# The first two steps of a pipelined transformer tower: another order of the work on VectorE, ScalarE, GpSimd and TensorE

### What is the reference?

```python
h = L0_tok_ref(x, mask, word_emb, pos_emb, type_emb, gamma, beta)      # gather, add, layernorm
h = h + L0_attn_ref(layernorm(h), wk, wq, wv)    # softmax over one axis of the scores, less the identity, times values
h = h + L0_ffn_ref(layernorm(h), ...)            # 16x16 attention between a token's heads, Wo, then 8 experts mixed by a softmax gate
h = h + L1_attn_ref(layernorm(h), Wq, Wk, Wv, Wo)  # causal attention with rotations
h = h + L1_ffn_ref(layernorm(h), ...)            # each token through the expert of its highest router logit
```

### What was edited?

In step 0 the reciprocal of tile 1's softmax sum (`values_ri(1)`) goes ahead of the row maxima of tile 0; the first attention's residual sum and second normalization of tile 1 go ahead of tile 2's embedding and normalization; ScalarE does tile 1's exponentials and value scaling before the second weight scaling; GpSimd and TensorE follow the same order. In step 1 the reciprocal of tile 3 and the block output of tile 0 go ahead of the embedding of tile 4. TensorE's projections of tile 2 no longer wait for `a_done` (those of tile 1 had no such wait, as the guard `due(t - 1)` is false there).

```diff
--- before.py
+++ after.py
@@ -484,8 +484,8 @@
         def step_0():
             less_values(1)
             positions(3)
+            second_roots(1)
             rstd("a1", 0, 2, 1e-5)
-            second_roots(1)
             rstd("a0", 1, 3, 1e-12)
             with_bias(1)
             less_values(2)
@@ -719,7 +719,8 @@
                 pe.wait_ge(s["wf_s"], 4)
             pe.wait_ge(s["b_xT"], t + 1)
             if due(t - 1):
-                pe.wait_ge(s["a_done"], min(t + 2, B))
+                if t > 2:
+                    pe.wait_ge(s["a_done"], min(t + 2, B))
                 pe.wait_ge(s["b_OT"], t - 1)
                 pe.wait_ge(s["b_x3"], t - 1)
             product(b5[:, D:D + P], kt(w_d), kt(xT0[t % 2]), "b_dn")
@@ -799,8 +800,8 @@
             idle(2, b7)
             maxima_values_T(0)
             pe.wait_ge(s["b_V"], 1)
+            normed_T(1)
             rows_T(2)
-            normed_T(1)
             attention_rows(2)
             attention_scores(2, b6)
 
@@ -1295,12 +1296,12 @@
             down_out(0)
             expert_scale(0)
             attention_rows_out(1)
-            expert_scale(1)
             attention_exp(1, b6)
             attention_values(1)
+            expert_scale(1)
             maxima_values_out(0)
+            normed_T_out(1)
             rows_T_out(2)
-            normed_T_out(1)
             attention_rows_out(2)
             attention_exp(2, b6)
 
@@ -1678,21 +1679,29 @@
             dve.wait_ge(s["a_hv"], z + 1)
             dve.tensor_tensor(h[:, z, :], bank[:, 0:D], h[:, z, :], ALU.add).then_inc(s["a_done"], 1)
 
+        def block_output(u):
+            dve.wait_ge(s["b_Wo"], u + 1)
+            dve.wait_ge(s["b_xb"], u + 1)
+            if due(u - 1):
+                dve.wait_ge(s["n2_ag"], u - 1)
+                dve.wait_ge(s["c_T"], u - 1)
+            dve.tensor_tensor(x3[u % 2], b5[:, D:2 * D], xb[u % 3], ALU.add).then_inc(s["b_x3"], 1)
+
         def step_0():
             projected(0)
             for part in range(3):
                 blocks_of(0, part)
             attention_max(1, b6)
+            values_ri(1)
             row_maxima(0)
-            values_ri(1)
+            attended(1, b6)
+            second_stats(1)
             embedding_normed(2, None)
             dve.wait_ge(s["a_h"], 3)
             stats("a1", h[:, 2, :], 0, 2)
-            attended(1, b6)
-            second_stats(1)
+            second_normed(1)
             embedded(3)
             attention_normed(2)
-            second_normed(1)
             embedding_normed(3, None)
             dve.wait_ge(s["a_h"], 4)
             stats("a1", h[:, 3, :], 1, 3)
@@ -1757,6 +1766,8 @@
                 attention_max(z, b4 if i > 1 else b6)
             if i == 1:
                 embedded(4)
+                values_ri(3)
+                block_output(0)
             if y is not None and i != -1:
                 embedding_normed(y, z if i == -2 else None)
             if y is not None and i < -1:
@@ -1764,7 +1775,7 @@
                 stats("a1", h[:, y, :], y % 2, y)
             if i == -3:
                 value_weights()
-            if z is not None and i > 0:
+            if z is not None and i > 1:
                 values_ri(z)
             if i == -2:
                 attended(0, b6)
@@ -1777,13 +1788,8 @@
                 third_pair(w)
             if i == B:
                 rotations(2, b4)
-            if u is not None:
-                dve.wait_ge(s["b_Wo"], u + 1)
-                dve.wait_ge(s["b_xb"], u + 1)
-                if due(u - 1):
-                    dve.wait_ge(s["n2_ag"], u - 1)
-                    dve.wait_ge(s["c_T"], u - 1)
-                dve.tensor_tensor(x3[u % 2], b5[:, D:2 * D], xb[u % 3], ALU.add).then_inc(s["b_x3"], 1)
+            if u is not None and i != 1:
+                block_output(u)
             if z is not None and i > 0:
                 attended(z, b4 if i > 1 else b6)
             if y is not None and i >= 0:
```

### Where does the old version spend its time?

How to read it: one execution, slowest core, us unless ns; L and a number is a source line. 1 busy time by engine, 2 the same in 40 slices (tenths; PEclk the granted TensorE clock), 3 DMA queues, 4 the chain that set the end, 5 groups by cost and what they waited for, 6 DMA issues and landing times.

```text
span 754.0 us, 16567 instructions
## 1 busy us (share of the span) xinstructions
PE 696.3 (92%) x5983; PEld 477.1 (63%) x5984; DVE 417.3 (55%) x912; ACT 271.9 (36%) x571; POOL 348.4 (46%) x590
## 2 busy tenths in 40 slices
PE   3877999999999999988999999989889999999992
PEld 1555666666666666555766677765457777777771
DVE  2565777777777776565676686663612222222220
ACT  1432444444444444334545555652011111111110
POOL 4635566677555554334544444432024444444431
PEclk9988999999999999999999999999999999999997
DMA  7600000000000000000440377500111111111110
GB/s 192 191 9 9 8 10 8 10 9 14 4 3 1 2 3 1 3 1 1 130 145 16 110 222 220 204 30 30 52 36 45 43 50 43 43 51 42 36 40 7
DMA packets 28053, 39.09 MB, mean 52 GB/s; under 512 B 5645, under 2 KB 21134, under 8 KB 27984
## 3 DMA queue, kind: packets, MB, share of 16 engines
q1 hardware_dynamic: 23088, 27.14, 11.6%
q0 software_dynamic: 4080, 10.23, 4.7%
q10 hardware_dynamic: 816, 0.79, 0.4%
HBM read 31.72 MB, written 7.21 MB: 52 GB/s over the span
## 4 chain that ended last, share of the span: by engine, by line
PE 82%; DVE 5%; ACT 3%; POOL 3%; issue 3%; DMA 2%; SPq 0%; ACTq 0%; POOLq 0%; DVEq 0%
PE PS L678 32%; PE PS L1153 15%; PE PS L1168 8%; PE PS L953 5%; PE PS L672 4%; PE PS L774 2%; PE PS L825 2%; POOL v_all L580 2%; PE PS L959 2%; PE PS L1000 2%; PE PS L863 2%; PE PS L1184 2%; PE PS L730 1%; PE PS L768 1%; PE PS L689 1%
## 5 line engine op out<-in xcount | busy, mean ns | idle before, releaser
L678 PE MATMUL PS<-W 128*128 128x512 f32 (+3 forms) x840 | 232.7, 422 | 12.6 <-DMA W<-in_L_attn_wvT 10.3
L678 PEld LDWEIGHTS PS<-W 128*128 128x128 f32 x840 | 134.0, 197 | 77.0 <-issue 44.8
L1153 PE MATMUL PS<-W,late 128*128 x368 | 116.5, 460 | 1.8 <-DVE late L2014 1.8
L1206 ACT ACTIVATE W<-PS 128x256 f32<-128x256 f32 (+1 forms) x178 | 64.7, 382 | 105.3 <-PE PS L672 48.3
L1153 PEld LDWEIGHTS PS<-W,late 128*128 128x128 f32 x368 | 68.0, 190 | 32.9 <-issue 2.3
L434 POOL TENSOR_SCALAR rs<-mv 128x1 f32<-128x1 f32 x80 | 18.5, 232 | 112.5 <-DVE mv L1509 111.0
L631 POOL DMA_INDIRECT out<-v_all,si x23 | 23.2, 1011 | 80.2 <-DVE v_all L1991 80.2
L452 POOL TENSOR_TENSOR rs<-rs,neghalf 128x1 f32<-128x1 f32 x96 | 54.7, 570 | 8.0
L2006 DVE TENSOR_TENSOR v_all<-PS,v_all 128x704 f32<-128x704 f32 x23 | 20.5, 892 | 57.6 <-PE PS L1153 57.6
L1206 ACT ACTIVATE late<-PS 128x512 f32<-128x512 f32 (+1 forms) x27 | 16.1, 597 | 98.1 <-PE PS L1184 76.6
L573 POOL TENSOR_TENSOR pad<-late 128x256 f32<-128x256 f32 x32 | 22.6, 728 | 54.7 <-DVE late L1844 54.7
(11 more groups left out here) (175 smaller groups left out, 1217.6 us busy)
## 6 DMA issues: line engine op xcount, KB each, us to landing
W<-in_gateT SPq DMA_DIRECT2D x8, 704.0 KB, 4.6
W<-in_upT SPq DMA_DIRECT2D x8, 704.0 KB, 5.9
W<-in_downT SPq DMA_DIRECT2D x8, 448.0 KB, 7.5
W<-in_L_ffn_We SPq DMA_DIRECT2D x8, 256.0 KB, 5.8
h_rows<-h SPq DMA_DIRECT2D x16, 128.0 KB, 1.9
W<-in_downT SPq DMA_DIRECT2D x8, 256.0 KB, 6.4
W<-W SPq DMA_DIRECT2D x64, 2.0 KB
xn_rows<-causal SPq DMA_DIRECT2D x8, 128.0 KB, 1.7
```

The costliest lines, as they stand in the source:

```text
L678: ins = pe.matmul(dst, a, b, start=n == 0, stop=n == len(lhsT) - 1)
L1153: ins = pe.matmul(PS[:, 1 + 2 * half + n, 0:IH], xsT[u][:, k, :], w, start=k == 0, stop=k == KD - 1)
L1206: act.activation(dst, src, ACT.Copy, **k).then_inc(s[sem], 1)
```

### How fast was the old version?

| what | value |
|---|---|
| median of 3 runs | 756.26 us (755.78 to 761.6) |
| the profiled execution: its own time, its span | 755.73 us, 754.0 us |
| PE busy | 696.3 us, 92% of the span |
| DVE, POOL, ACT busy | 417.3, 348.4, 271.9 us |
| PE in the chain that ended last | 82% of the span |
| steps 3 and 4 by the windows 83.0:101.3 and 101.3:119.4 | 18.3 and 18.1 us each, PE busy all of it |
| PE busy in window 38.5:41.4 (step 0) | 0.85 of 2.90 us |
| PE busy in window 64.1:68.2 (end of step 1) | 0.00 of 4.10 us |

### What happened to the run time?

New time over old: 0.9928, so faster.

The changed kernel takes 753.02 us (median of 9 runs, 750.8 to 753.88); the kernel before took 757.82 us, also in 9 runs. The ratio is 0.9928 with a 95% interval of 0.9907 to 0.9949, so 5.5 us less (3.9 to 7.0). Six of the 9 runs of the kernel before lie at 755.78 to 758.26 us and three at 760.42 to 761.6, while the changed kernel has none above 753.88; the profile of the kernel before is of one of the six, so it doesn't show what made the three longer.

The account below looks back on a forecast made before the run. Past the fill TensorE was taken to set the time. Step 1's wait 2.8, the dropped wait 0.1 and the clock 1.5, less 0.5 for step 0, gave 3.9 us saved: 752.3 us, range 749.3 to 756.0 us.

Parts of the forecast that it names:

- TensorE's saving in the fill is kept to the end: Past the fill TensorE sets the time, so what the fill saves on it moves the whole run forward.
- The wait in step 1 falls by 2.8 us: TensorE's 4.15 us wait before tile 3's output product: with the reciprocal earlier, the product starts near 65.4, saving 2.8 us.
- With the block output earlier, the next transposes don't wait: In step 1 the block output also comes earlier, so the next transposes don't wait; no size of its own.
- The clock behind it stays high, at even odds, 1.5 us: After step 1's shorter idle, the granted clock may stay high, recovering about 3.1 us; at even odds, 1.5 us.
- The dropped wait is worth 0.1 us: Removing TensorE's wait for the attention sum of tile 3 before tile 2's projections saves 0.1 us.
- Step 0 loses 0.5 us: In step 0 tile 2's normalized rows come near 45.5 instead of 44.75, so TensorE's attention rows start about 0.5 us later.

### Why the prediction held in its total and missed in one step

The main cause of the measured gain is one wait of TensorE in step 1, and the half clock that it brought about. TensorE stood 4.15 us before the output product of tile 3 and then ran 7.1 us at a granted clock of 0.56; after the change it stands 1.24 us and runs the same window at 1.00. The way from that product to tile 4's fell from 19.65 to 16.47 us, and the wait itself by 2.9 us: 6.1 us in all. Of the 3.2 us on the way, 2.6 are the clock alone: with nothing reordered, unused matmuls in the old wait brought the same way to 17.05 us. The edits of step 0 give back about 0.7 to 1.3 us by the traces. Step 1's edits alone, with the dropped wait, kept the whole gain (ratio 0.9909, 0.9884 to 0.9934). The measured ratio of the full change is 0.9928 (0.9907 to 0.9949), 5.5 us.

Point by point:

- *TensorE's saving in the fill is kept to the end.* It held as far as the second layer's attention goes: from tile 4's block scores (119.89 against 116.86 us) to that attention's last output (519.7 against 516.7 us) the lead stays at 3.0 us in the profiles.
- *The wait in step 1 falls by 2.8 us.* It held: from 4.15 to 1.24 us, 2.9 us. The reciprocal of tile 3's softmax sum stood behind tile 4's embedding, which it doesn't need. No run moves the reciprocal without the block output; that the reciprocal is the one that counts is read from the profiles, where ScalarE's scaling waits for it and TensorE for the scaling.
- *With the block output earlier, the next transposes don't wait.* They didn't wait before either: the block output ended at 67.95 us there, ahead of the output product at 68.22, and ends at 68.12 us now, ahead of the product at 68.36. It entered the sum with nothing, and no run moves it alone.
- *The clock behind it stays high, at even odds, 1.5 us.* It stayed high in all three profiled kernels that had the reorder and no unfilled wait behind it, and is worth more than the entry, which was half of 3.1 us for the even odds: filling the old wait with 16 unused matmuls, with nothing else changed, held the clock at 1.00 and took 2.7 us (1.1 to 4.2) off the kernel before. The Trainium skill, in "TensorE: Matmul & The Clock Gate", section "What's actually happening", says that the throttled state is the default and activity releases it. These traces agree: 0.56 behind a bare wait, 1.00 behind the filled one. The return took its time, though: with the dropped wait put back, the clock was 0.50 over 11.2 us in which TensorE was busy for 11.17.
- *The dropped wait is worth 0.1 us.* This is the step that failed. The price fits the place of the wait in the old order. There the awaited sum of tile 3 ended 0.03 us after TensorE was free (69.90 against 69.87 us), as the kernel before shows:

```profile
69.24 0.63 PE L672 MATMUL PS<-ident,W 128*128 128x128 f32 x2
...
69.48 0.42 DVE L1679 TENSOR_TENSOR h<-PS,h 128x256 f32<-128x256 f32 x1 [1.53 <-PE PS L768]
```

Dropping the wait alone moved nothing that the times can tell (ratio 0.9988, 0.9968 to 1.0008). In the new order TensorE is there sooner after tile 3's scores, while the sum is held on VectorE by tile 4's embedding, which waits for GpSimd's root: the sum ends at 70.94 us, and the projections start at 69.11. With the wait put back the kernel took 761.55 us, slower than the kernel before (ratio 1.0043, 1.0022 to 1.0064). The reorder pays only together with the dropped wait. TensorE then stood 1.76 us, and its clock was 0.50 for the 11.2 us behind; with 7 unused matmuls in that stand the ratio was 0.9983 (0.9957 to 1.0008). In the profiles the stand costs about 2.0 us and the clock 6.5 us; in the times the filling won back about 4.5 of the 8.5 us, and its profile shows a further half-clock stretch in the second layer (0.77 at 355 to 370 us).
- *Step 0 loses 0.5 us.* The mechanism was right and the size was off. Tile 2's normalized rows start 7.19 us behind the start of the row maxima in place of 5.92, 1.3 us later, not 0.75. GpSimd does three small operations for tile 1 before tile 2's root, and VectorE waits 0.95 us for that root; the rest is tile 1's normalization, now ahead of tile 2's on VectorE. TensorE's block scores of tile 1 come 0.7 to 1.3 us later after those of tile 0 in the profiles with these edits (23.2 to 23.7 us against 22.5 to 22.6). The times don't settle the size: step 0's edits alone gave 0.9992 (0.9975 to 1.0009), but with the 12 longer of the 29 runs of the kernel before (759.17 us and above) left aside they are 1.0 us slower, which is an indication and no more.

The sum foresaw 3.9 us less and 5.5 us were measured. That the forecast of 752.3 us lies within 0.7 us of the measured 753.02 is partly luck: it starts from 756.26 us, the median of three runs, and the kernel before took 757.82 us in nine. The clock entered at even odds with 1.5 us and brought 2.6 to 3.2; step 0 cost somewhat more than its 0.5 us. By the traces the terms come to 2.9 + 3.2 less 1.3, 4.8 us. The total came out close although the dropped wait was sized at 0.1 us, because the other entries were already worked out as if TensorE could go on at once: the dropped wait is no gain on top of them, it is the condition under which they hold.

The spans of the two profiles differ by only 1.9 us, since the profiled run after had a lower clock at 30.0 to 38.5 us (0.62 against 0.80), ahead of everything that the change moves, and again near 542 us (0.69 against 1.00). In that first stretch the kernel with step 1's edits alone shows 0.80 and the one with step 0's alone 0.64. Step 0's edits don't explain it: with them and the dropped wait put back it is 0.80, with that wait filled or not. That the number of slow matmuls varies from run to run with the same kernel is what the Trainium skill says of a kernel's start, in "TensorE: Matmul & The Clock Gate", section "What's actually happening"; the profiles show the like inside the kernel, as far as one of each can tell.

### What carries over to other kernels?

Here a wait that ended 0.03 us after its engine was free was cheap only in that order of work; once the engine comes earlier, work out the end of every wait behind it anew. On TensorE the stand was the smaller part of a wait's price: 1.76 us of it brought 6.5 us of lost clock in the profiles, so try to fill what can't be removed. Where a small chain moves ahead of a root that others need, look for when that root's input is ready: three operations on one column on GpSimd, 1.58 us from 44.96 to 46.54 us, made VectorE wait 0.95 us. And compare the granted clock stretch by stretch before the spans of two profiles: here they differ by 1.9 us and the medians by 4.8.

### What did the runs show of the hardware?

TensorE's clock did not need a long stand to fall: behind waits of 1.24 and 1.76 us with 0.9 us of work between them it was 0.50 for 11.2 us of unbroken work, longer than the stretch behind the single stand of 4.15 us, whose window of 7.10 us shows 0.56. Behind the single wait of 1.24 us it stayed at 1.00. Nor is the fall certain: all eight profiles have the same stand of 1.47 to 1.48 us in the second layer (at about 350 to 360 us). Behind it the clock stayed at 1.00 in five, and in the three with the dropped wait put back, that wait filled, and the wait dropped alone it was 0.77, 0.77 and 0.89 in the window 355:370. GpSimd's root of one column took 0.55 to 0.59 us in most places and 0.78 us at 44.07 us in the kernel after. The same root took 0.78 us in all four profiles with step 0's edits and 0.57 us in the other four; no run here says why.
